# A graph layer's edge sort on one core: ranks of a group laid out block by block in PSUM

## What was changed

The 343 ranks of a half (7 columns by 49 blocks) lie in PSUM with the block as the outer index and the column as the inner one, where before the column was the outer one. Three places follow. The first matmul of a half writes its outputs in the order in which it reads `eq`, one after the other. VectorE's maximum over the blocks reads with a step of 7 elements (28 bytes), where before it read neighbours. The transposes that fill the base write with a step of 7 elements, once in the kernel.

```diff
@@ reduce_rank (VectorE)
                 v.tensor_reduce(place[:, g * TC:(g + 1) * TC].rearrange("p (h t) -> p h t", h=2),
-                                halves(z_ps[:, rank_buffer(g), :])[:, :, 0:HT * NB].rearrange("p h (t b) -> p h t b", b=NB),
+                                halves(z_ps[:, rank_buffer(g), :])[:, :, 0:HT * NB].rearrange("p h (b t) -> p h t b", b=NB),
                                 AX_X, ALU.max).then_inc(reduced, 1)
@@ rank (TensorE)
                     to = z_ps[:, b, h * 512:h * 512 + HT * NB]
-                    pe.matmul(to.rearrange("p (t b) -> p b t", b=NB), before_bf[:, :],
+                    pe.matmul(to.rearrange("p (b t) -> p b t", b=NB), before_bf[:, :],
                               eq[:, q, :, j * TC + h * HT:j * TC + (h + 1) * HT], start=True, stop=False)
@@ base of the ranks (TensorE, once)
             for t in range(TC):
-                mm = pe.transpose(base_ps[:, t // HT, t % HT * NB:(t % HT + 1) * NB],
+                mm = pe.transpose(base_ps[:, t // HT, :].rearrange("g (b t) -> g t b", t=HT)[:, t % HT, :],
                                   count.rearrange("b (g t) -> b t g", t=TC)[:, t, :], ident[0:NB, 0:NB])
```

## The computation

```python
z = jnp.concatenate([h[src], h[dst], edge_feat], axis=1)       # 100000 x 266
g = jax.nn.sigmoid(z @ gate_w + gate_b)
c = jax.nn.softplus(z @ cand_w + cand_b)
agg = jax.ops.segment_sum(g * c, src, num_segments=6250)        # 6250 x 128
agg_bn = (agg - mean) * jax.lax.rsqrt(var + BN_EPS) * bn_gamma + bn_beta   # mean, var over the nodes
return _layernorm(x + jax.nn.softplus(h + agg_bn))
```

## Where the time went without the edit

| | before |
|---|---|
| median of three runs, us | 1796.56 (1796.25 to 1799.03) |
| profiled execution, us | 1793.87 |
| its span, us | 1792.1 |
| granted TensorE clock, mean of the span | 0.944 |
| TensorE matmul busy, us | 1323.4 (74%) |
| VectorE busy, us | 1388.4 (77%) |
| ScalarE busy, us | 1278.9 (71%) |
| GpSimd busy, us | 1211.1 (68%) |
| 100 to 400 us: TensorE / VectorE busy, us | 272.0 / 265.8 of 300 |

### Its profile

One profiled execution on the slowest core, in us unless ns is written; L12 is line 12 of the kernel. 1 busy time (PEld: TensorE's weight loads), 2 busy tenths in 40 slices (PEclk: granted clock), 3 DMA queues, 4 the chain that ended last, 5 costly groups with the idle time before them and its releaser, 6 DMA issues.

```text
span 1792.1 us, 39283 instructions
## 1 busy us (share of the span) xinstructions
PE 1323.4 (74%) x9280; PEld 966.5 (54%) x9281; DVE 1388.4 (77%) x3090; ACT 1278.9 (71%) x2290; POOL 1211.1 (68%) x1210
## 2 busy tenths in 40 slices
PE   4889998998678777777777777777777777766630
PEld 2234343433366666666666666666666666655510
DVE  4698998898667777777777777777777777755687
ACT  0255555555488888888888888888888888866636
POOL 2156665566677777777777777777777777765346
PEclk8699999999898999999999999999999999988865
DMA  9122222212244444444444444444444444478802
GB/s 369 48 68 76 66 73 68 72 59 64 72 112 108 115 112 113 109 114 112 113 113 108 111 112 112 112 114 112 112 113 113 112 114 112 114 90 85 131 0 72
DMA packets 201574, 183.86 MB, mean 103 GB/s; under 512 B 138726, under 2 KB 158260, under 8 KB 201524
## 3 DMA queue, kind: packets, MB, share of 16 engines
q0 software_dynamic: 50176, 132.19, 29.0%
q1 hardware_dynamic: 143156, 35.59, 9.2%
q10 hardware_dynamic: 8192, 15.48, 2.3%
HBM read 143.60 MB, written 39.51 MB: 102 GB/s over the span
## 4 chain that ended last, share of the span: by engine, by line
POOL 42%; issue 23%; DVE 13%; PE 13%; DMA 4%; ACT 2%; ACTq 2%; POOLq 0%; DVEq 0%; SPq 0%
POOL rows L492 41%; DVE hot L822 5%; PE attr_ps L1015 2%; PE hot_ps L1015 2%; DMA rec<-records 2%; PE z_ps L1007 2%; PE z_ps L1004 2%; DMA rows<-dst_table,rec 2%; ACTq L549 2%; PE z_ps L1044 1%; DVE rows L814 1%; PE z_ps L1045 1%; DVE shared L789 1%; DVE rows L730 1%; DVE hot L976 1%
## 5 line engine op out<-in xcount | busy, mean ns | idle before, releaser
L492 POOL DMA_INDIRECT rows<-dst_table,rec x896 | 907.5, 1013 | 296.3 <-issue 270.3
L640 ACT ACTIVATE shared<-shared 128x1024 f32<-128x1024 f32 x672 | 720.1, 1072 | 0.2
L893 DVE TENSOR_TENSOR shared<-z_ps,rows 128x768 f32<-128x768 f32 x224 | 214.6, 958 | 277.9 <-PE z_ps L1125 276.4
L1144 PE MATMUL z_ps<-tables,rows 128*128 x2688 | 420.5, 280 | 0.0
L1125 PE MATMUL z_ps<-rows,ident 128*128 128x256 f32 x448 | 159.6, 439 | 305.0 <-DMA rows<-dst_table,rec 305.0
L484 POOL DMA_INDIRECT records<-stage,chunk_row x224 | 240.9, 1075 | 192.5 <-issue 111.2
L1144 PEld LDWEIGHTS z_ps<-tables,rows 128*128 128x128 bf16 x2688 | 269.3, 100 | 36.8 <-issue 1.4
L911 DVE SCALAR_TENSOR_TENSOR shared<-shared 128x1024 f32<-128x1024 f32 x224 | 273.1, 1219 | 0.1
L886 DVE TENSOR_TENSOR agg<-agg,sum_ps 128x128 f32 x896 | 251.3, 280 | 4.8 <-DVE agg L886 4.8
L1125 PEld LDWEIGHTS z_ps<-rows,ident 128*128 128x128 f32 x448 | 68.0, 191 | 346.5 <-DMA rows<-dst_table,rec 346.5
L1142 PE MATMUL z_ps<-w_stack,attr_t 128*128 128x256 bf16 x896 | 250.9, 280 | 0.0
(11 more groups left out here) (187 smaller groups left out, 1574.9 us busy)
## 6 DMA issues: line engine op xcount, KB each, us to landing
records<-agg ACTq DMA_DIRECT2D x8, 1792.0 KB, 17.1
rec<-records SPq DMA_DIRECT2D x224, 64.0 KB, 2.2
rows<-dst_table,rec POOLq DMA_INDIRECT x896
dst_table<-dst_out SPq DMA_DIRECT2D x49, 128.0 KB
shared<-in_edge_attr_dram SPq DMA_DIRECT2D x13, 280.0 KB, 2.9
records<-stage,chunk_row POOLq DMA_INDIRECT x224, 2.3
x_in<-in_x_dram SPq DMA_DIRECT2D x48, 64.0 KB, 1.9
out_dram<-agg SPq DMA_DIRECT2D x6, 448.0 KB
```

Source lines behind the costliest of these rows:

```text
L492: pool.indirect_dma_start(out=dst_rows[:, r, j, :], out_offset=None, in_=dst_table, in_offset=bass.IndirectOffsetOnAxis(ap=rec[:, r, j, DS ...
L640: nc.scalar.activation(to[:, b, :], source[:, b, :], function, **scaling).then_inc(logs_ready, 1)
L893: v.tensor_tensor(z[:, b, 0:(G - 1) * D2], z_ps[:, b, 0:(G - 1) * D2], dst_rows[:, r, 0:G - 1, :].rearrange("p j d -> p (j d)"), ALU.add). ...
L1144: mm = pe.matmul(to, hot_t[:, b, j * P:(j + 1) * P], tables[:, bass.ds(at[j] * (3 * D2) + k * D2, D2)], start=False, stop=k == 2 and j < G ...
```

## Forecast, written ahead of the run

In the sorting stage VectorE and TensorE take turns on the chain that ends last, neither bounding it alone. A gain of 10 us on TensorE, less 1 to 2 us on VectorE, gave 1788 us, between 1776 and 1801.

## On the chip

About level: a run takes 0.43% less time than it did.

| | before | after |
|---|---|---|
| median of seven runs, us | 1798.96 (1795.97 to 1799.47) | 1789.89 (1787.59 to 1792.98) |
| ratio, 95% interval | | 0.9957 [0.9945, 0.9969] |
| profiled execution, us / its span, us | 1793.87 / 1792.1 | 1789.89 / 1788.1 |
| TensorE matmul busy, us | 1323.4 | 1305.3 |
| VectorE busy, us | 1388.4 | 1386.3 |

The kernel is faster by 0.43% (0.31 to 0.55%), 7.7 us of 1799. The granted clock is 1.00 from 100 to 450 us in both traces, so the matmuls of the sort compare at one clock.

The account below looks back on a forecast made before the run.

Parts of the forecast that it names:

- the matmul is dear because of its writes, not its reads: Sorting stage, first matmul of each half: the 0.19 us price is the 196-byte writes', not the reads' in runs of seven.
- each such matmul gives back 0.19 us of TensorE, 21 us in all: Sorting stage: 112 first matmuls, 0.39 us each where two base matmuls need 0.40, give back 21 us of TensorE time.
- of this 16 us lie on the path and VectorE leaves 10: Sorting chain: about 16 us of the saving lies on the path; VectorE becomes the limit sooner, so 10 us count.
- VectorE's steps of 28 bytes cost 1 to 2 us: VectorE's maximum, 56 times, reads PSUM at 28-byte steps: nothing if free, charged 1 to 2 us in the likeliest case.
- The way to the slower side: VectorE's maximum: strided reads cost 0.7 ns per element, 28 us, two thirds on the path, giving 1805 us; slower had 0.18.
- the transposes of the base are short: Filling the base: its 14 transposes are short; no size in us was given.

## Review

### Why the prediction was right, and where its terms were off

The forecast was 1788 us, from a time before of 1796.56 us: 10 us gained on TensorE, less 1 to 2 us lost on VectorE. The kernel went from 1798.96 to 1789.89 us.

The main cause is the writes to PSUM of the first matmul of each half of a rank. With steps of 196 bytes from one output to the next it took 462 ns (median), in order 354 ns, over the same 343 columns; the reads of the equality table were the same. An extra copy of this matmul was put on the changed kernel, written once in order and once at these steps, with nothing else different: the copy took 354 and 462 ns, and at steps the sort ended 9.3 us later and the time was 7.4 us longer. The change itself moved the end of the sort, taken as the start of its last matmul, by 8.4 us (467.4 to 459.0 us) and the time by 0.43%, 7.7 us. The Trainium skill, in Advanced Engine Details and Errata, section Memory Cachelines, says that PSUM's lines hold two fp32 values and that "Any non-contiguous AP significantly slows down matmuls"; the trace agrees, with 462 against 354 ns, for steps of 196 bytes.

Point by point:

- That the matmul is dear because of its writes, not its reads: right. It was left as a condition in the prediction. An extra matmul that read the table in order took 462 ns when it wrote at 196-byte steps and 319 ns when it wrote in order.
- That each such matmul gives back 0.19 us of TensorE, 21 us in all: too much, and the term that was off. The prediction set the 0.39 us for which such a matmul holds TensorE against 0.20 us, half of what the two matmuls behind it need, which add the base. The 0.39 us is right for both halves (0.39 and 0.40 us from its start to the next matmul's, in one rank), but written in order it still holds TensorE for 0.29 and 0.28 us: 0.11 us saved, some 12 us in 112. Two things in it are not the write's. Its reads in runs of seven, which the change leaves as they were, make it 354 ns where a read in order took 319. And about 0.1 us goes with the step to the base matmuls: with the matmul issued twice, the copy that its twin follows held TensorE for 0.17 and 0.21 us, the one that the base matmuls follow for 0.27 and 0.29 us. Why that step costs this stays open.
- That of this 16 us lie on the path and VectorE leaves 10: close in the outcome, 8.4 us at the end of the sort, in part by luck. From the first to the last matmul that uses the one-hot tables, 5.8 of 10.5 us passed on (55%) where 10 of 21 stood (48%): a share about right, of a saving half as large. The other 2.6 us came from a stretch that the prediction did not price apart: the five groups ranked before the sort begins, at a granted clock of 0.50, where the matmul held TensorE for 0.69 us before and 0.40 us after. Extra matmuls on the changed kernel, counted in the same way, passed on a like share: 5.7 of 14.5 us (read and written in order), 8.5 of 18.5 us (runs of seven, written in order) and 15.5 of 28.5 us (runs of seven, written at steps), 39 to 54%. The rest meets VectorE: its one-hot tables grew from 15.0% to 17.6% of the chain's first 640 us, and TensorE waited 5.1 us longer for them.
- That VectorE's steps of 28 bytes cost 1 to 2 us: no cost is seen, 864 against 866 ns for the maximum. The way to the slower side, 0.7 ns per element and 28 us in all, did not come. It was drawn from two small operations 41 ns apart, neither of which reads PSUM at steps: the spread one reads SBUF at 56-byte steps. Two kernels, both with a slower matmul, one with VectorE reading neighbours and one at 28-byte steps, took 1810.22 and 1809.56 us.
- That the transposes of the base are short: right; 282 and 280 ns (median), once in the kernel.

Not tried: writes at 28-byte steps with the reads in runs of seven, and the changed kernel beside the experiments on their chip. Their times are compared with each other and with the kernel before on that chip, and with the changed kernel by traces alone.

### What to carry to other kernels

When one layout in PSUM is written by a matmul and read by VectorE, try giving the order to the matmul: here the writes at 196-byte steps cost 108 ns per 343 columns, and VectorE's 28-byte steps nothing. Change the layout, not the order of the walk: walking the columns so that the writes come in order but the moving operand is read at 112-byte steps made the matmul 783 ns and the kernel 1.25% slower. Price a matmul by the time from its start to the next one's, not by a single piece of the chain, and ask what it would still take without the fault: the cheaper matmul beside it, taken as the measure here, was too low by 0.08 us of 0.28. Then multiply by the share that such time passes on, here 39 to 55% where TensorE and VectorE take turns, and price a stretch at another granted clock by itself.

### What the runs showed of the hardware

- Here the order in which a matmul reads its moving operand from SBUF weighed more than the order of its writes. Bf16 reads at 112-byte steps took 783 ns for 343 columns with in-order writes and 784 ns with 28-byte writes; runs of seven (14 bytes) took 354 ns and a read in order 319 ns, both written in order. The Trainium skill, Advanced Engine Details and Errata, section Memory Cachelines, says that reads which change the 16-byte line of SBUF at each access pay a penalty; the trace agrees, with 783 against 354 ns.
- The reads at 112-byte steps took as long at either clock: 781 to 811 ns over all 112 matmuls, of which the first ten ran at a granted clock of 0.50 and most of the rest at 1.00. Writes at 196-byte steps did not: the matmul held TensorE for 0.69 us at 0.50 and 0.39 us at 1.00.
- The prices of reads and writes do not simply add: writes at 196-byte steps took 462 ns both with runs of seven and with reads in order, though these differ by 35 ns when written in order. What writes at 28-byte steps cost is not shown; behind reads at 112-byte steps they added nothing.
- VectorE's fp32 maximum over PSUM takes as long at 28-byte steps as among neighbours: 864 and 866 ns for 686 elements.
